# The last sums behind the last attend, and one VectorE operation for two banks, in a two-layer graph kernel

### Which function is being tuned?

```python
h = max(layernorm(x), 0)
Wh = h @ W
e = leaky_relu((Wh @ a1)[:, None] + (Wh @ a2)[None, :], 0.2)
attention = softmax(where(adj > 0, e, -9e15), axis=1)
x = x + elu(attention @ Wh)                  # first layer: rows of adj

h = max(layernorm(x), 0)
deg = adj.sum(axis=0)
agg = einsum('ji,jd->id', adj, h)            # second layer: columns of adj
x = x + max(agg @ U.T / deg[:, None], 0)
```

### Which lines change?

The sums of the units from `HELD` = 208 on are no longer run between the attends: the last 20 attends run without sums, and 32 units of sums follow behind the last attend, before the loop of eight groups. From unit 209 on odd units go into banks 2 and 3 of `psA` and even ones into `psL`. VectorE adds both banks of a unit in one operation. The last strip's `post` runs through the same steps as the others: on GpSimd, with the small VectorE steps placed behind the held adds that `LAST_POST` names, and with ScalarE's steps. In the final loop one VectorE operation takes the maximum with zero and multiplies by 1/deg, and GpSimd then adds `x1`; GpSimd's earlier multiply by zero and add into `x1s` are gone.

```diff
+HELD = (NS * NC - SLOTS) * UC
+LAST_POST = {7: 2, 13: 5, 16: 6, 18: 7}
...
+        def pair(v):
+            return psA[:, 2:4] if v >= HELD and v % 2 else psL
         def sum_bank(v, i):
-            return psA[:, 2 + i] if v >= NU - US and v % 2 == 0 else psL[:, i]
+            return pair(v)[:, i]
...
-                if s < NS - 1:
+                if s < NS:
                     post(s, k)
...
             for f in range(8):
                 tiles = slice(8 * f, 8 * f + 8)
-                pool.wait_ge(sem("f_rdeg"), f + 1)
-                pool.tensor_scalar(rzero[:, tiles], rdeg[:, tiles], 0.0, 1.0, ALU.mult,
-                                   ALU.mult).then_inc(sem("f_rzero"), 1)
-                pool.wait_ge(sem("f_rzero"), f + 1)
-                pool.tensor_tensor(x1s[:, tiles, :], x1s[:, tiles, :], columns(rzero, tiles.start, tiles.stop, D),
-                                   ALU.add).then_inc(sem("f_x1"), 1)
+                pool.wait_ge(sem("f_mean"), f + 1)
+                pool.tensor_tensor(outs[:, tiles, :], outs[:, tiles, :], x1s[:, tiles, :],
+                                   ALU.add).then_inc(sem("f_out"), 1)
...
             def add(v):
-                for i in range(2):
-                    ct = 2 * GT * (v % US) + GT * i
-                    dve.wait_ge(l2_done, 2 * v + i + 1)
-                    after(dve, added, 2 * (v - US) + i + 1)
-                    dve.tensor_tensor(acc[:, ct:ct + GT, :], acc[:, ct:ct + GT, :],
-                                      psL[:, i, 0:GW].rearrange("p (t w) -> p t w", w=HW),
-                                      ALU.add).then_inc(added, 1)
+                ct = 2 * GT * (v % US)
+                dve.wait_ge(l2_done, 2 * v + 2)
+                after(dve, added, 2 * (v - US) + 2)
+                held = acc[:, ct:ct + 2 * GT, :].rearrange("p (i t) w -> p i (t w)", i=2)
+                dve.tensor_tensor(held, held, pair(v)[:, :, 0:GW], ALU.add).then_inc(added, 2)
...
-                if u > LAG:
+                if LAG < u <= HELD + LAG:
                     add(u - LAG - 1)
...
+            for w in range(NU - US - HELD):
+                add(HELD + w)
+                if w in LAST_POST:
+                    post(NS - 1, LAST_POST[w])
...
-                    dve.tensor_tensor(outs[:, tiles, :], psA[:, (f - 1) % 2, :].rearrange("p (t d) -> p t d", t=8),
-                                      columns(rdeg, tiles.start, tiles.stop, D), ALU.mult).then_inc(sem("f_mean"), 1)
-                    need("f_mean", f)
-                    need("f_x1", f)
-                    dve.scalar_tensor_tensor(out=outs[:, tiles, :], in0=outs[:, tiles, :], scalar=0.0,
-                                             in1=x1s[:, tiles, :], op0=ALU.max, op1=ALU.add).then_inc(sem("f_out"), 1)
+                    dve.scalar_tensor_tensor(out=outs[:, tiles, :], in0=psA[:, (f - 1) % 2, :].rearrange("p (t d) -> p t d", t=8),
+                                             scalar=0.0, in1=columns(rdeg, tiles.start, tiles.stop, D),
+                                             op0=ALU.max, op1=ALU.mult).then_inc(sem("f_mean"), 1)
...
             scaled(NS - 1)
...
+            for k in range(8):
+                post(NS - 1, k)
...
                 # in TensorE's sums(v)
-                if v == NU - US:
+                if v == HELD + 1:
                     need("att_ready", 2 * NB)
-                before = v - 1 if v <= NU - US else v - 2
+                before = v - 1 if v <= HELD else v - 2
...
-                if u >= LAG:
+                if LAG <= u < HELD + LAG:
                     sums(u - LAG)
...
-            for v in range(NU - LAG, NU - US):
+            for v in range(HELD, NU - US):
                 sums(v)
```

### Where does the old version spend its time?

One profiled execution on the slowest core, in us unless ns is written; L12 is line 12 of the kernel. 1 busy time (PEld: TensorE's weight loads), 2 busy tenths in 40 slices (PEclk: granted clock), 3 DMA queues, 4 the chain that ended last, 5 costly groups with the idle time before them and its releaser, 6 DMA issues.

```text
span 910.2 us, 33898 instructions
## 1 busy us (share of the span) xinstructions
PE 865.6 (95%) x14676; PEld 856.7 (94%) x14676; DVE 754.6 (83%) x1548; ACT 560.7 (62%) x992; POOL 306.7 (34%) x571
## 2 busy tenths in 40 slices
PE   5678999999999999999999999999999999999696
PEld 5578999999999999999999999999999999999685
DVE  6897878888788888888887888888888878888787
ACT  4575786766576656766576656767675766666111
POOL 3564334342241324243342314243332413232022
PEclk9689999999999999999999999999999999999998
DMA  7999999797979979797969889797969799720133
GB/s 137 146 201 108 113 112 104 79 100 76 105 79 100 100 80 98 79 98 79 104 73 104 93 89 98 79 98 79 103 74 104 83 96 104 75 30 7 43 82 70
DMA packets 52021, 83.80 MB, mean 92 GB/s; under 512 B 10464, under 2 KB 18720, under 8 KB 51616
## 3 DMA queue, kind: packets, MB, share of 16 engines
q0 software_dynamic: 33792, 67.11, 75.3%
q1 hardware_dynamic: 16880, 13.47, 5.2%
q10 hardware_dynamic: 1200, 1.05, 0.4%
HBM read 278.73 MB, written 4.23 MB: 311 GB/s over the span
## 4 chain that ended last, share of the span: by engine, by line
PE 87%; DVE 6%; issue 3%; ACT 1%; POOL 0%; DVEq 0%; ACTq 0%; POOLq 0%
PE psA L943 49%; PE psL L965 23%; PE psT L924 12%; DVE sums L711 1%; ACT below L790 1%; DVE masks L538 1%; PE psL L910 1%; DVE sums L551 0%; DVE adj_ring L730 0%; DVE V L601 0%; DVE masks L542 0%; ACT att L801 0%; POOL p L296 0%; PE psA L901 0%; DVE adj_ring L722 0%
## 5 line engine op out<-in xcount | busy, mean ns | idle before, releaser
L790 ACT ACTIVATE below<-s_rows,t_column 128x512 int8<-128x512 f32 x768 | 485.1, 721 | 81.6 <-DVE masks L538 81.6
L943 PE MATMUL psA<-V,masks 128*128 128x130 f16 x8192 | 511.6, 221 | 10.9 <-DVE masks L542 10.9
L943 PEld LDWEIGHTS psA<-V,masks 128*128 128x128 fp8e4 x8192 | 479.8, 99 | 11.9 <-issue 10.9
L551 DVE TENSOR_TENSOR sums<-sums,psL 128x258 f32<-128x258 f32 x480 | 202.4, 423 | 112.4 <-PE psL L965 104.0
L965 PE MATMUL psL<-h,adj_ring 128*128 128x129 f16 x3968 | 266.9, 221 | 7.9 <-DVE sums L551 7.6
L965 PEld LDWEIGHTS psL<-h,adj_ring 128*128 128x128 fp8e4 x3968 | 236.5, 98 | 9.8 <-DVE sums L551 9.8
L538 DVE TENSOR_TENSOR masks<-psT,below 128x1024 uint16<-128x1024 uint16 x256 | 174.8, 683 | 13.3 <-PE psT L924 10.7
L542 DVE TENSOR_TENSOR masks<-psT,masks 128x1024 uint16<-128x1024 uint16 x256 | 176.9, 691 | 8.9
L924 PE MATMUL psT<-ident,adj_ring 128*128 128x128 bf16 x2048 | 157.7, 220 | 0.0
L211 POOL DMA_DIRECT2D adj_ring<-adj x64 | 50.7, 792 | 265.7 <-PE psL L965 247.0
L529 DVE TENSOR_SCALAR below<-s_rows,neg_t_column 128x512 int8<-128x512 f32 x256 | 137.5, 537 | 0.0
(11 more groups left out here) (160 smaller groups left out, 402.8 us busy)
## 6 DMA issues: line engine op xcount, KB each, us to landing
adj_ring<-adj POOLq DMA_DIRECT2D x64, 1024.0 KB, 15.1
s_rows<-s_dram SPq DMA_DIRECT2D x2, 1536.0 KB, 18.6
xb<-x SPq DMA_DIRECT2D x16, 128.0 KB, 7.7
x_dram<-xb SPq DMA_DIRECT2D x16, 128.0 KB, 3.1
out<-adj_ring SPq DMA_DIRECT2D x8, 256.0 KB, 2.6
adj_ring<-x SPq DMA_DIRECT2D x2, 512.0 KB, 5.9
adj_ring<-x ACTq DMA_DIRECT2D x2, 512.0 KB, 6.2
s_rows<-s_dram SPq DMA_DIRECT2D x1, 768.0 KB, 8.9
```

The lines of the kernel that those rows point to most:

```text
L551: dve.tensor_tensor(acc[:, ct:ct + GT, :], acc[:, ct:ct + GT, :], psL[:, i, 0:GW].rearrange("p (t w) -> p t w", w=HW), ALU.add).then_inc(a ...
L790: last = act.activation(G[:, u % GB, q, :, l], srow[:, rows], ACT.Sign, bias=tcol[:, tile:tile + 1])
L943: last = pe.matmul(psA[:, b, VW * k:VW * k + VW], mask[:, q, b * P:b * P + P, l], V[:, tile, VP * k:VP * k + VW], start=(c == 0 and q == 0 ...
```

### How fast was the old version?

| | us |
|---|---|
| median of three runs (lowest, highest) | 914.61 (910.25, 915.15) |
| the profiled execution's own time | 912.28 |
| its span | 910.2 |
| TensorE (PE) busy | 865.6 (95%) |
| VectorE (DVE) busy | 754.6 (83%) |
| ScalarE (ACT) busy | 560.7 (62%) |
| GpSimd (POOL) busy | 306.7 (34%) |

### What did the forecast say?

TensorE was taken to bound the kernel up to the last attend, VectorE behind it before the change. An 11 us earlier final loop, plus 5.6 saved in it, minus 0.4, gave about 16 us: 898.0 us, range 892 to 905.

### Did it help?

Change in run time: -0.61%.

The kernel takes 908.5 us, median of 14 runs (904.28 to 910.34), against 913.85 us of the kernel before in the same comparison (14 runs, 910.25 to 915.15). The ratio is 0.9939, 95% interval 0.9926 to 0.9953: faster by about 5.4 us, 0.6%, where 16 us were forecast. The profiled execution took 909.89 us; its span is 907.9.

The account below looks back on a forecast made before the run.

Parts of the forecast that it names:

- the stretch in which sums still run between the attends: Up to the last attend: TensorE sets the pace, busy for all of 200 to 700 us; forecast difference 0.
- The attends without sums: Last 20 attends: without sums each follows in 2.26 us instead of 3.16, bringing the last attend forward by 18 us.
- The held sums: Behind the last attend: 32 units at TensorE's 0.90 us take 28.8 us, plus 1.5 for waits, against 23.3 before.
- the rival of the forecast: Behind the last attend: held sums don't overlap their adds, 59 us instead of 29, kernel about 928 us; slower 0.02.
- The last strip's post on GpSimd: Behind the last attend: some 23 us with its waits, fitting beside the held sums.
- The final loop: Loop at the end: a group takes 3.4 us instead of 4.20, so seven periods save 5.6 us.
- the end, with GpSimd's add: Very end of the final loop: GpSimd's add costs about 0.4 us more.

### Why was the prediction right in part and missed the size?

The prediction said that holding back 20 units of sums brings the last attend forward by 18 us, that 32 units of sums behind it cost 7 us more than the old end of the last strip, that the final loop gains 5.2 us, and that the kernel so comes to 898 us with a range of 892 to 905. It came to 908.5. (Attends are TensorE's products for the first layer, sums those for the second; a strip has 16 units of each.)

**The main cause: an add that got shorter made another operation longer.** The prediction took the stretch in which sums still run between the attends as unchanged, since TensorE is busy all the time there, and so put the new add's effect on it at nothing. That step failed. Units 28 to 236 took 665.18 instead of 658.04 us in the profiles, 0.52 us in each strip of 16 units: 7.1 us of the 10.9 by which the sum was off. The new add spans both PSUM banks of a unit and can only start when the second is done; before, the first bank's add began while TensorE filled the second. VectorE's next operation, `below` (the comparison from which a unit's masks are made), which before had started 0.03 us ahead of a load on GpSimd, now started 0.30 us behind it, and waited for that load's issue and for the 1.12 us addition at the start of the strip's post: 1.88 us instead of 0.48. TensorE, whose next work in order was the attend with these masks, then stood 0.35 us for them, and the strip took 0.52 us longer.

That this is the cause was tried from both sides. With two adds per unit in this stretch, and the rest of the change kept, the stretch took 658.04 us and the kernel 901.73. With the single add kept and GpSimd's addition made to wait until `below` was done (0.38 us), the stretch took 658.36 us and the kernel 899.37. Both are in the range that was forecast; the rest of the sum was off by 3.8 us. The late add by itself costs at most 0.3 us in the stretch, as the run with GpSimd's wait shows; the collision costs the rest.

The traces show who collides with whom. `below` (one input, in SBUF, no PSUM operand) stood still beside GpSimd. The two mask operations, which read one operand from PSUM, ran beside the same GpSimd addition in the kernel before (at 698.27 and 698.98 us, the addition from 698.67 to 699.79) and kept to 0.68 and 0.69 us. The Trainium skill, page "SBUF — State Buffer", section "Who interferes with whom", states this as a lock: VectorE and GpSimd share one pair of SBUF ports, an operation in a 2-port mode, which `tensor_scalar` can enter, takes it for its whole length, and whoever comes first keeps it while the other "fully blocks". The trace agrees on the blocking: 1.88 us against 0.48, with the end 0.30 us behind GpSimd's. On the order it agrees only in part: `below` is recorded 0.46 us ahead of the addition, yet the addition, which started 0.02 us behind the end of the load's issue, went first. `below` so lost to two GpSimd instructions in a row. In which mode it ran, no run here shows.

**The attends without sums: right in kind, 18 us put at 18, measured 16.3.** Two things make up the 1.7 us. First, worth 0.9 us, the sum counted one unit too many: between unit 236 and the sums behind the last attend only 19 units of sums stood, 17.1 us; the 20th is the one at 847.98 us, which already belongs to the 23.3 us of the old end. Second, worth 0.8 us, the prediction took 2.26 us for each attend, since ScalarE and VectorE had held this pace early in the kernel before, beside a strip's post. Most attends have it (831.38, 833.64 and 835.90 are starts of three in a row), but once ScalarE ran late, and TensorE waited 0.77 us. In the timeline after, ScalarE waits for GpSimd in a step of the strip's post, then VectorE for ScalarE's `below`, and then TensorE for VectorE:

```profile
820.77 0.42 ACT L737 ACTIVATE p<-p 128x256 f32<-128x256 f32 x1 [1.78 <-POOL p L299]
...
823.12 0.69 DVE L538 TENSOR_TENSOR masks<-psT,below 128x1024 uint16<-128x1024 uint16 x1 [1.50 <-ACT below L713]
...
823.84 0.69 DVE L542 TENSOR_TENSOR masks<-psT,masks 128x1024 uint16<-128x1024 uint16 x1
...
824.59 1.99 PE L865 MATMUL psA<-V,masks 128*128 128x130 f16 x32 [0.77 <-DVE masks L542]
```

The same wait stands in the early stretch that the pace was read from, in the timeline of the kernel before:

```profile
118.73 1.99 PE L943 MATMUL psA<-V,masks 128*128 128x130 f16 x32 [0.77 <-DVE masks L542]
```

**The held sums: 28.8 us plus 1.5 forecast, 32.5 measured.** They overlap with their adds, so the rival of the forecast (59 us, 1.85 a unit, if they took turns) didn't come about. (Where they did take turns, in the kernel before with the single add alone and one pair of banks, a unit took 2.03 us at full clock.) But two pairs of banks don't hide the hand-over whole. In the timeline after:

```profile
842.93 1.08 PE L887 MATMUL psA<-h,adj_ring 128*128 128x129 f16 x16
...
844.11 0.69 DVE L551 TENSOR_TENSOR sums<-sums,psA 128x516 f32<-128x516 f32 x1 [0.46 <-PE psA L887]
...
844.85 1.08 PE L887 MATMUL psA<-h,adj_ring 128*128 128x129 f16 x16
```

The next product into the same banks starts 0.05 us after the add ends (844.80). Two units so take 1.92 us, 0.96 a unit instead of 0.90, and 32 of them 30.7. Another 0.97 us is a gap on TensorE at 868.3 in which it waited for nothing that the profile shows; its cause stays open. The remaining 0.9 us are small delays, the longest, 0.3 us, where two small VectorE steps of the last strip's post came ahead of an add. The last strip's post on GpSimd took 24.5 us, where 23 were forecast, and ended at 867.4, well ahead of the final loop at 874.3.

**The final loop: right in kind, and near in size because two misses offset each other.** A group took 4.20 us before and was forecast at 3.4; it takes 3.20 (TensorE's own work; between the second group and the last it has no waits there). The seven periods so saved 6.6 us and not 5.6. But the first group's result came 0.55 us later behind the loop's start, and the end, with GpSimd's add, took 0.7 us longer and not 0.4. The whole loop got 5.33 us shorter, where 5.2 were forecast. The last VectorE operation of a group took 1.36 us beside GpSimd before, reading two operands from SBUF; the one that now stands in its place and in that of the multiply ahead of it reads one of its two from PSUM and takes 0.64 us, while GpSimd's addition now takes 1.27 instead of 1.04 us, off the path:

```profile
887.45 0.64 DVE L656 SCALAR_TENSOR_TENSOR adj_ring<-psA,adj_ring 128x512 f32<-128x512 f32 x1
...
890.65 0.64 DVE L656 SCALAR_TENSOR_TENSOR adj_ring<-psA,adj_ring 128x512 f32<-128x512 f32 x1
...
891.37 1.27 POOL L392 TENSOR_TENSOR adj_ring<-adj_ring 128x512 f32<-128x512 f32 x1 [1.93 <-DVE adj_ring L656]
```

Put together: -16.2 forecast, +7.1 for the strips, +1.7 for the attends, +2.2 for the held sums, -0.1 for the loop: -5.3, close to the medians' -5.4. The two profiles differ by only 2.3 us, since the profiled execution of the changed kernel also lost 3 us ahead of unit 12, which the last section takes up. That the medians owe nothing to the start isn't shown.

### What carries over to other kernels?

Merging two operations that follow two producers makes one that waits for the later producer: look not only at its own length but at where it pushes the operations behind it, and at what the other engines do at that moment. Here a shift of 0.3 us decided whether VectorE or GpSimd came first to SBUF; the one on the path lost, and a wait of 0.38 us on the other, put at the right place, gave it back (908.5 to 899.4 us). Merging also takes away the room to work ahead: with one pair of banks the single add made TensorE and VectorE take turns. A pace that is read from an early stretch should be read over the whole of it, waits included. And a forecast that calls a stretch unchanged because its busiest engine is full should still price what the change does to the engines that feed it.

### What was not expected of the hardware?

A memory fill by GpSimd stopped `below`, VectorE's comparison for the masks, for as long as it lasted. Near the start GpSimd clears `sums` in 7.00 us; in the timeline after:

```profile
74.78 7.91 DVE L529 TENSOR_SCALAR below<-s_rows,neg_t_column 128x512 int8<-128x512 f32 x1
...
75.41 7.00 POOL L281 MEMSET sums<- 128x8256 f32 x1
...
84.16 3.62 PE L865 MATMUL psA<-V,masks 128*128 128x130 f16 x32 [5.09 <-DVE masks L542]
```

In the kernel before, a `below` started 0.94 us ahead of the fill and was done in 0.48 us; the mask operations at 76.77 and 77.49 took their usual 0.69 us beside the fill; and it caught the two operations behind them, a small `tensor_scalar` at 78.10 and the next `below` at 78.30 (4.62 and 4.70 us long). So the masks of one unit more were made before VectorE stood still. The masks of unit 12 were made at 89.14 us before and at 92.25 after, which are the 3 us by which the two profiles differ at the start. In the three kernels that were run beside them they were made at 91.68, 87.56 and 90.87. The granted TensorE clock from 60 to 92 us differed as well (0.89 before, 0.84 after, and 0.79, 0.92 and 0.68 in the three), so how much is due to which operation is caught, and how much to the clock, stays open. Whether the start also makes the 5 us by which runs of one kernel differ (910.25 to 915.15 before) was not tried.

The single add of two banks (516 elements) took 0.69 us, against 0.42 for one of 258: it saves VectorE time, and cost the kernel before 21.7 us when made alone, of which the strips' 13 x 0.52 = 6.8 us are one part, and taking turns on one pair of banks, with the clock at half behind it, another 9.8 (33.1 us behind the attends against 23.3). The final loop, which began at half clock, took 1.8 us longer in the profile; the rest was not taken apart.
